# Eight one-hot pairs in the ring of the sums, and small products of four pairs together

### What is the reference?

```python
e = jnp.einsum('ehd,hd->eh', act, att)
m = jax.ops.segment_max(e, dst, num_segments=n)
p = jnp.exp(e - m[dst])
denom = jax.ops.segment_sum(p, dst, num_segments=n)
alpha = p / (denom[dst] + 1e-16)
out = jax.ops.segment_sum(alpha[..., None] * xl[src], dst, num_segments=n)
```

### What was edited?

The ring of one-hot pairs has eight slots where it had four: slots 4 to 7 lie in the room of an earlier tile, which becomes larger for it. TensorE sums the rows of four pairs and after them the small products of these four pairs, and the slots come free after these. The loops of all three engines take eight pairs a turn, and sixteen columns are read into registers for a turn. The middle range ends at pair 20, the last seven pairs stand behind the loops.

```diff
--- before.py
+++ after.py
@@ -41,7 +41,8 @@
 WARMING = 10
 SLOTS = 3
 LINED = 160
-RANGES = ((0, 4), (4, 24), (24, PAIRS))
+RANGES = ((0, 4), (4, 20), (20, PAIRS))
+ROUND = 8
 XR_BANKS = (4, 2, 3)
 UP_BANKS = ((5, 0), (6, 1), (5, 0), (3, 0)) + ((4, 4),) * (NB - 4)
 DOWN_BANKS = (0, 3)
@@ -194,7 +195,8 @@
         msg = sb("msg", [P, 2, 2 * ROW])
         weighted = msg[:, :, 0:W2]
         scratch = sb("scratch", [P, 4 * HID])
-        onehotT = sb("onehotT", [BN, SLOTS, 2, P])
+        turned_room = sb("turned_room", [P, 4 * 2 * BN])
+        onehotT = turned_room[0:BN, 0:SLOTS * 2 * P].rearrange("p (s u e) -> p s u e", s=SLOTS, u=2)
         q_max = sb("q_max", [P, NQ])
         q_scale = sb("q_scale", [P, NQ])
         stats = sb("stats", [BN, 2, 6])
@@ -230,7 +232,10 @@
         passed = ty[:, 40:40 + 2 * STEPS].rearrange("p (g s) -> p g s", g=2)
         tile_no = ty[:, 400:400 + STEPS]
         chosen = ty[:, 600:600 + 2 * STEPS].rearrange("p (g s) -> p g s", g=2)
-        wide_onehot = ty[:, 0:8 * BN].rearrange("p (s u n) -> p s u n", s=4, u=2)
+        def wide_onehot(slot):
+            room = ty if slot < 4 else turned_room[:, :]
+            return room[:, slot % 4 * 2 * BN:(slot % 4 + 1) * 2 * BN].rearrange("p (u n) -> p u n", u=2)
+
         sum_distance = att_row[:, 0:2 * BN].rearrange("p (u n) -> p u n", u=2)
         inside = ty[:, 40:40 + STEPS]
         inside2 = ty[:, 40 + STEPS:40 + 2 * STEPS]
@@ -247,7 +252,7 @@
         rel_pair = ty[0:PAIRS, 0:P].bitcast(mybir.dt.bfloat16)
         apart = ty[0:BN, P:5 * P].rearrange("p (s e) -> p s e", s=2)
         rel_inside = ty[:, 600:600 + STEPS]
-        run_room = onehotT[0:H].rearrange("p s u e -> p (s u e)")
+        run_room = turned_room[0:H, :]
         turned = run_room[:, 0:4 * PAIRS].rearrange("p (a q) -> p a q", a=4)
         run_l = run_room[:, 4 * PAIRS:5 * PAIRS + 1]
         run_r = run_room[:, 5 * PAIRS + 1:6 * PAIRS + 2]
@@ -338,7 +343,7 @@
 
         def parts_at(i, s):
             at = s * PARTS * 2
-            return in_bytes(parts_all)[:, bass.ds(at if i is None else i * (8 * PARTS * 2) + at, PARTS * 2)].bitcast(bf16)
+            return in_bytes(parts_all)[:, bass.ds(at if i is None else i * (2 * ROUND * PARTS * 2) + at, PARTS * 2)].bitcast(bf16)
 
         def group_at(base, i, g, words, span=4):
 
@@ -647,20 +652,21 @@
 
             def sum_onehots(i, g):
 
-                number = g if i is None else 4 * i + g
+                number = g if i is None else ROUND * i + g
                 at = 2 * g * WORD
                 k = g if g < 4 else g // 2 + 2
+                made = k if i is None else ROUND // 2 * i + k
                 if k:
-                    act.wait_ge(sum_onehot, k if i is None else 2 * i + k)
+                    act.wait_ge(sum_onehot, made)
                 for u in range(2):
-                    rel_one = row_at(rel_all, at + u * WORD if i is None else i * (8 * WORD) + at + u * WORD, 1)
+                    rel_one = row_at(rel_all, at + u * WORD if i is None else i * (2 * ROUND * WORD) + at + u * WORD, 1)
                     done = nc.scalar.activation(sum_distance[:, u, :], count_row[:, 0:BN], ACT.Abs, bias=rel_one, scale=-1.0)
                 done.then_inc(sum_apart, 1)
-                act.wait_ge(sum_apart, k + 1 if i is None else 2 * i + k + 1)
-                if i is not None or g >= 4:
-
-                    act.wait_ge(step_summed, number - 3)
-                nc.scalar.activation(wide_onehot[:, g % 4, :, :], sum_distance, ACT.Relu, bias=1.0,
+                act.wait_ge(sum_apart, made + 1)
+                if i is not None or g >= ROUND:
+
+                    act.wait_ge(step_summed, number - ROUND + 1)
+                nc.scalar.activation(wide_onehot(g % ROUND), sum_distance, ACT.Relu, bias=1.0,
                                      scale=-1.0).then_inc(sum_onehot, 1)
 
             for g in range(4):
@@ -699,9 +705,9 @@
             sum_onehots(None, 13)
             middle_parts(2)
             sum_onehots(None, 15)
-            with act.Fori(0, PAIRS // 4 - 4) as i:
-                sum_onehots(i, 17)
-                sum_onehots(i, 19)
+            with act.Fori(0, (PAIRS - 2 * ROUND) // ROUND) as i:
+                for g in range(2 * ROUND + 1, 3 * ROUND, 2):
+                    sum_onehots(i, g)
             sum_onehots(None, PAIRS - 2)
 
             act.wait_ge(shares_in, 1)
@@ -1117,13 +1123,15 @@
 
             def weigh_source(i, g):
                 if g % 2 == 0 and g >= 4:
-                    nc.vector.tensor_tensor(wide_onehot[:, g % 4, :, :],
+                    if g >= ROUND:
+                        dve.wait_ge(step_summed, (g if i is None else ROUND * i + g) - ROUND + 1)
+                    nc.vector.tensor_tensor(wide_onehot(g % ROUND),
                                             count_row[:, 0:BN].unsqueeze(1).broadcast_to([P, 2, BN]),
-                                            group_at(rel_all, i, g, 2).unsqueeze(2).broadcast_to([P, 2, BN]), ALU.is_equal)
+                                            group_at(rel_all, i, g, 2, ROUND).unsqueeze(2).broadcast_to([P, 2, BN]), ALU.is_equal)
 
                 def part(base, words):
                     at = g * 2 * words * WORD
-                    return row_at(base, at if i is None else i * (8 * words * WORD) + at, 2 * words)
+                    return row_at(base, at if i is None else i * (2 * ROUND * words * WORD) + at, 2 * words)
 
                 rows = part(arena[:, :], ROW).rearrange("p (u f) -> p u f", u=2)[:, :, 0:HID].rearrange(
                     "p u (h d) -> p u h d", h=H)
@@ -1144,7 +1152,6 @@
 
             def weigh_four(first):
                 for g in range(first, first + 4):
-                    dve.wait_ge(step_summed, g - 3)
                     weigh_source(None, g)
 
             below_max(0)
@@ -1169,13 +1176,10 @@
             weigh_four(12)
             leave_last(2)
             dve.wait_ge(exp_done, 3)
-            with dve.Fori(0, PAIRS // 4 - 4) as i:
-                for g in range(16, 20):
-
-                    dve.wait_ge(step_summed, 4 * i + g - 3)
+            with dve.Fori(0, (PAIRS - 2 * ROUND) // ROUND) as i:
+                for g in range(2 * ROUND, 3 * ROUND):
                     weigh_source(i, g)
-            for g in range(PAIRS - PAIRS % 4, PAIRS):
-                dve.wait_ge(step_summed, g - 3)
+            for g in range(PAIRS - PAIRS % ROUND, PAIRS):
                 weigh_source(None, g)
 
 
@@ -1546,26 +1550,32 @@
                 mm(bank[n][:, :], zeros_bf[:, 0:P], zeros_bf, start=True, stop=True)
 
             def sum_rows(i, g, slot, columns):
-                pe.wait_ge(weighted_ready, g + 1 if i is None else 4 * i + g + 1)
+                pe.wait_ge(weighted_ready, g + 1 if i is None else ROUND * i + g + 1)
                 if g < 4:
 
                     pe.wait_ge(sum_onehot, g + 1)
                 elif slot % 2:
-                    pe.wait_ge(sum_onehot, g // 2 + 3 if i is None else 2 * i + g // 2 + 3)
+                    pe.wait_ge(sum_onehot, g // 2 + 3 if i is None else ROUND // 2 * i + g // 2 + 3)
                 for u in range(2):
-                    mm(sums_all[:, bass.ds(columns[u], HID)], wide_onehot[:, slot, u, :], step_part(i, g, u, arena[:, :], ROW)[:, 0:HID],
+                    mm(sums_all[:, bass.ds(columns[u], HID)], wide_onehot(slot)[:, u, :], step_part(i, g, u, arena[:, :], ROW)[:, 0:HID],
                        start=False, stop=True, skip_group_check=True)
 
             def step_part(i, g, u, base, words):
                 at = (2 * g + u) * words * WORD
-                return row_at(base, at if i is None else i * (8 * words * WORD) + at, words)
+                return row_at(base, at if i is None else i * (2 * ROUND * words * WORD) + at, words)
 
             def sum_parts(i, g, slot, columns):
                 for u in range(2):
                     last = mm(bank[5][0:BN, bass.ds(columns[u] >> 3, PARTS)],
-                              wide_onehot[:, slot, u, :].bitcast(bf16).rearrange("p (n w) -> p n w", w=2)[:, :, 1],
+                              wide_onehot(slot)[:, u, :].bitcast(bf16).rearrange("p (n w) -> p n w", w=2)[:, :, 1],
                               parts_at(i, 2 * g + u), start=False, stop=True, skip_group_check=True)
                 last.then_inc(step_summed, 1)
+
+            def sum_several(i, first, begin, end, columns):
+                for u in range(begin, end):
+                    sum_rows(i, first + u, (first + u) % ROUND, columns[2 * u:2 * u + 2])
+                for u in range(begin, end):
+                    sum_parts(i, first + u, (first + u) % ROUND, columns[2 * u:2 * u + 2])
 
             columns = columns_of(0, 8)
             for u in range(4):
@@ -1576,16 +1586,14 @@
             for n in (1, 2):
                 first, last = RANGES[n]
                 pe.wait_ge(parts_ready, n + 1)
-                with pe.Fori(0, (last - first) // 4) as i:
```

(17 more changed lines are left out.)

### What did one profiled run look like?

How to read it: one execution, slowest core, us unless ns; L and a number is a source line. 1 busy time by engine, 2 the same in 40 slices (tenths; PEclk the granted TensorE clock), 3 DMA queues, 4 the chain that set the end, 5 groups by cost and what they waited for, 6 DMA issues and landing times.

```text
span 618.5 us, 8430 instructions
## 1 busy us (share of the span) xinstructions
PE 547.8 (89%) x2295; PEld 385.7 (62%) x2296; DVE 490.8 (79%) x929; ACT 216.3 (35%) x468; POOL 170.3 (28%) x188
## 2 busy tenths in 40 slices
PE   7999987889898888872999999669889999999996
PEld 6888856667666565651788888235546555555552
DVE  4875789798988985458898786799979999999833
ACT  0114544555454533323655543022313122221210
POOL 0000777777777777760000000000000000000000
PEclk9999999898999999996799999788979999999999
DMA  8972455555555443430000499500001111011112
GB/s 283 346 212 55 124 162 165 171 171 161 160 151 144 130 119 105 109 97 0 2 0 0 97 255 211 201 0 2 0 1 33 33 35 33 1 33 34 34 33 66
DMA packets 37479, 61.39 MB, mean 99 GB/s; under 512 B 5176, under 2 KB 27305, under 8 KB 37453
## 3 DMA queue, kind: packets, MB, share of 16 engines
q1 hardware_dynamic: 29485, 38.96, 22.0%
q0 software_dynamic: 7968, 22.11, 13.3%
HBM read 50.31 MB, written 10.75 MB: 99 GB/s over the span
## 4 chain that ended last, share of the span: by engine, by line
PE 50%; POOL 22%; DVE 12%; issue 8%; DMA 5%; ACT 1%; SPq 0%; ACTq 0%; DVEq 0%
POOL arena L516 22%; PE psum L1556 13%; PE psum L1623 11%; PE psum L1643 8%; PE psum L1347 6%; PE psum L1603 5%; DMA arena<-xl_table,idx 5%; PE psum L1363 1%; PE psum L1612 1%; PE psum L1565 1%; DVE arena L884 1%; DVE arena L876 1%; DVE arena L885 1%; DVE arena L886 1%; DVE q_max L873 1%
## 5 line engine op out<-in xcount | busy, mean ns | idle before, releaser
L516 POOL DMA_INDIRECT arena<-xl_table,idx x166 | 160.3, 966 | 62.8 <-issue 48.1
L1453 PE MATMUL psum<-arena,slide 128*128 (+1 forms) x332 | 103.4, 393 | 13.7 <-DMA arena<-xl_table,idx 12.9
L1448 PE MATMUL psum<-xr_all,onehotT 125*128 x332 | 102.4, 390 | 0.1
L1623 PE MATMUL psum<-arena 128*125 128x352 f32 x320 | 99.5, 470 | 1.8 <-ACT arena L727 1.8
L1001 DVE SCALAR_TENSOR_TENSOR msg<-psum,att_row 128x512 f32<-128x512 f32 x83 | 57.0, 687 | 42.4 <-PE psum L1453 41.4
L1556 PE MATMUL psum<-arena,scratch 128*125 (+1 forms) x332 | 88.6, 406 | 1.1 <-DVE arena L1130 0.9
L1623 PEld LDWEIGHTS psum<-arena 128*125 128x125 f32 x320 | 61.4, 192 | 40.8 <-issue 7.6
L524 POOL TENSOR_TENSOR r_y<-r_a,r_half 125x1 f32<-125x1 f32 x10 | 5.8, 583 | 277.4 <-DVE r_a L1244 277.4
L1453 PEld LDWEIGHTS psum<-arena,slide 128*128 128x128 f32 x332 | 60.4, 191 | 34.4 <-issue 17.1
L594 ACT ACTIVATE scratch<-psum,part_no 125x256 f32<-125x256 f32 x83 | 39.0, 470 | 95.6 <-PE psum L1438 93.3
L1448 PEld LDWEIGHTS psum<-xr_all,onehotT 125*128 125x128 f32 x332 | 57.6, 192 | 10.5 <-issue 0.4
(11 more groups left out here) (224 smaller groups left out, 691.7 us busy)
## 6 DMA issues: line engine op xcount, KB each, us to landing
arena<-xT SPq DMA_DIRECT2D x5, 1000.0 KB, 9.9
arena<-x SPq DMA_DIRECT2D x9, 512.0 KB, 9.5
arena<-x SPq DMA_DIRECT2D x1, 4480.0 KB
out<-arena SPq DMA_DIRECT2D x10, 448.0 KB
arena<-gu_table SPq DMA_DIRECT2D x1, 2816.0 KB, 37.6
arena<-xl_table,idx POOLq DMA_INDIRECT x166, 2.8
arena<-f_gu SPq DMA_DIRECT2D x5, 512.0 KB, 5.1
gu_table<-arena SPq DMA_DIRECT2D x5, 512.0 KB, 4.0
```

What stands on the lines that cost most here:

```text
L516: nc.gpsimd.indirect_dma_start(out=gathered[:, s, :], out_offset=None, in_=xl_table[:, :], in_offset=bass.IndirectOffsetOnAxis(ap=idx[:, s ...
L1448: mm(messages_at(g)[:, u * HID:(u + 1) * HID], onehotT[:, g % SLOTS, u, :], xr_all[0:BN, bass.ds(columns[u], HID)], start=True, stop=False)
L1453: last = mm(messages_at(g)[:, u * HID:(u + 1) * HID], ident, row_at(arena[:, :], at if i is None else i * (2 * SPAN * ROW * WORD) + at, HI ...
L1623: last = mm(bank[5 + half][0:BN, 0:INTER], xqT[:, k, :], gu_sb[:, k, half * INTER:(half + 1) * INTER], start=(k == 0), stop=(k == KC - 1))
```

### How long did it take before?

| | |
|---|---|
| time, median of 3 runs | 619.09 us (618.34 to 620.46) |
| profiled execution, its time and its span | 620.31 us, span 618.5 us |
| granted TensorE clock, mean | 0.961 |
| TensorE busy, share of the span | 89% |
| VectorE busy | 79% |
| ScalarE busy | 35% |
| rows of the sums (TensorE, 332 records) | 296.4 to 387.0 us |
| weighing of the rows (VectorE, 83) | 0.686 us each |
| one-hot of an even pair (VectorE) | 0.418 us each |
| one-hot of an odd pair (ScalarE) | two steps of 0.39 us and one of 0.41 us |
| granted clock, 290 to 300 us and 300 to 392 us | 0.50 and 1.00 |

### What was expected?

TensorE was taken to set the pace, without a gap, in the stage of the sums; savings of 2.6, 0.8 and 0.5 us, 3.9 us in all, were to reach the end: 615.2 us, range 612.8 to 618.8.

### Faster or slower?

Change in run time: -0.72%.

The kernel with the change takes 615.71 us (median of 5 runs, 615.33 to 616.88) where the kernel before took 619.09 us (618.34 to 620.46, 5 runs). The ratio is 0.9928, 95% interval 0.9903 to 0.9952: it is faster, by 3.4 us between the medians.

What follows compares the result with a forecast made beforehand.

Steps and rivals of the forecast that it cites:

- Grouping: TensorE in the sums: four pairs with small products together take 3.99 us instead of 4.12, 2.6 us over 20 groups.
- Turns of the loop: TensorE's loop in the sums: a turn costs 0.07 to 0.15 us; half of 20 turns go, about 0.8 us.
- The larger ring: Start of the sums: VectorE's 1.32 us wait for slot 0 goes, TensorE stood idle 0.93 us behind it; counted 0.5.
- VectorE's work on the bf16 parts of the third range: VectorE's 3.4 us of work on the third range gives back part of the larger ring's gain, leaving 0.5 us.
- The danger named: Sequencer starves TensorE at turns of the loop: 0.7 us lost for ten turns or so, 622 us; slower 0.08.

### Why was the prediction right?

The forecast was 615.2 us, the measured time 615.71. The cause of the gain is the one that was forecast: TensorE's own sequence in the stage of the sums is shorter. From the first small products (the bf16 ones) to the end of the sums it took 85.40 us before (85.54 in a second trace) and 81.09 us after, 4.31 us less. The terms came out with other sizes than in the forecast, whose sum was 3.9 us. They were measured in one order, the loops first, then the ring, then the grouping; in another order they may differ, which was not run.

- **Grouping, forecast 2.6 us (0.13 us for each group of four pairs): right in size in the loop, halved in the sum.** With the ring and the loops of eight but the small products of each pair right behind its rows, four pairs took 4.126 us; with the small products of four pairs together they take 3.982 us, 0.144 us less, 2.03 us between pair 20 and pair 76. Over the whole stretch the grouping is worth only 1.05 us (82.14 against 81.09). The last seven pairs add 0.24 us, but 1.22 us are lost up to pair 20: pair 12 begins 1.14 us late (the profile shows 0.99 us of idle time), pair 20 0.25 us and pair 4 0.38 us, less what the grouping saves between them. The 0.38 us are no effect of the grouping, for TensorE's code up to there is the same. The column load ahead of pair 4 began 7.4 us behind the memset that ends the maxima in both traces, but the first small products at 9.01 us in the one and, with less work at half clock, at 8.00 us in the other, where the load was no longer hidden. Without these 0.38 us the grouping would be worth 1.4 us, an estimate from the two traces.
- **Turns of the loop, forecast 0.8 us (half as many turns, each as dear): undersized.** With only the loops changed, four pairs took 4.126 us instead of 4.233 and no turn could be seen any more from pair 20 on: 1.49 us between pair 20 and pair 76, 1.4 us in all (84.00 against 85.40, and 84.01 in a second trace). The turn at pair 12 cost 0.71 us, and the head gained nothing. The step that failed is that a turn has a fixed price. Its price is the part of the column load that the sequencer's lead does not cover. In loops of four pairs the load of eight columns (0.59 us) and 0.3 us behind it needed 0.88 us, and at the turn at 341.62 us in the kernel before the sequencer was 0.75 us ahead of the point at which the rows could have begun, so the turn cost 0.13 us. In loops of eight the load of sixteen needs 1.4 us, and in the steady loop the sequencer is 1.9 us ahead (2.0 in the changed kernel); at pair 12 it was not, and there the turn cost 0.71 us. Two loads of eight in a turn of eight pairs cost nothing in the steady loop either. Why the lead grows farther into the loop, and only in the longer turns, was not separated.
- **The larger ring, forecast 0.5 us: undersized.** Added to loops of eight it shortened the head up to pair 20 from 18.82 to 16.95 us, 1.87 us, and nothing behind it (57.77 and 57.78 us from pair 20 to pair 76). Two effects make it up. VectorE begins its one-hots ahead of the first small products instead of waiting 1.32 us for them, so pair 4 begins 1.08 us sooner after them. And VectorE, and with it the sequencer, is earlier against TensorE: at pair 12 the column load starts 2.05 us ahead of the rows instead of 1.40, so the 0.71 us at this turn vanish, which the forecast did not have. VectorE's work on the bf16 parts of the third range, which was to eat the gain up, fits into the lead there. In the loop TensorE never waited for a one-hot.
- **The danger named, that the sequencer can't feed eight small products and sixteen column loads: it happened, at the first three turns and not at ten.** In the trace they cost 0.38 us at pair 4, 1.14 at pair 12 and 0.25 at pair 20; each time the rows began 0.3 us behind the end of the column load. Only the loops of eight, without groups, cost 0.71 us at pair 12, so the load of sixteen columns was part of it without the grouping. At pair 12 TensorE stood idle 0.99 us although the weighing of this pair had begun 2.3 us earlier (312.15, 314.48). The sequencer had waited for the weighing of pair 11 until 310.8 us, needed 0.16 us for each of the eight small products that TensorE runs 0.06 us apart, started to load the sixteen columns only at 313.1 us, behind the small products' first start at 312.89, and the load took 1.11 us. With the columns in two loads of eight the gap is 0.37 us and the stretch 80.30 us, 0.79 us shorter than after; of this 0.37 us are there at pair 4, where the shorter load is hidden. Farther into the loop the eight small products start 0.06 us apart, as was read from those ahead of the loops, and nothing starves.

So three terms of 1.4, 1.86 and 1.05 us stand where 0.8, 0.5 and 2.6 were forecast, 4.3 against 3.9. The mechanisms were the right ones, but that the total is so close is luck: the errors have opposite signs. Groups of two in the old ring, without the other parts, shortened the stretch by 0.93 us and gave no difference in time that could be measured (ratio 0.9996, 0.9976 to 1.0016).

How much of the stretch reaches the time is less well known than the stretch: 4.31 us there, 3.4 us between the medians. The stretches ahead of it and behind it differ by up to 3 us between two traces of the kernel before, at unchanged code. The kernel with only the loops had 1.4 us less in its stretch and a time that was 1.0 us more than that of before (ratio 1.0017, 1.0003 to 1.0032); that was not explained.

### What carries over to other kernels?

When TensorE is busy without a gap, read the distances between starts: here 0.09 us behind each return from bf16 products of 25 columns to fp32 rows and 0.1 us at each turn of a loop were hidden under 100% busy time. Small products that stand together pay for the return once, but they also run out faster than the sequencer can issue them (0.06 us apart against 0.16 here), so whatever it has to do next, such as loading registers at the head of a turn, should be short or placed behind long work. A larger ring was worth what the consumer waited at the start, which can be read from the first wait for a free slot (1.1 us here), and the stall at a turn that the earlier start then covered (0.7 us); it gave nothing where the producer was faster anyway.

### What did the runs show of the hardware?

- A load of eight column registers took TensorE's sequencer 0.59 us and one of sixteen 1.11 us, and the first matmul came 0.3 us after it; it was free where the sequencer was that far ahead (2.0 us in the steady loop after). Where it wasn't, the profile named a VectorE weighing that had ended 1.65 us before (0.99 us at pair 12) and 0.87 us before (0.22 us at pair 4).
- Ahead of a bf16 matmul of 25 columns the sequencer's register work took 0.16 us, while eight such matmuls, once issued, started 0.06 us apart. The sequencer waited for a semaphore of VectorE to 310.8 us and reached the next column load only 2.3 us later.
- Eight bf16 matmuls of 25 columns, each with its own weights of 125 columns, started 0.06 us apart (0.59 us for all, the last with 0.18). The Trainium skill, "TensorE: Matmul & The Clock Gate", section "LDWEIGHTS (loading the stationary operand)", gives the number of columns divided by 1.2 as the ns of a weight load, 104 ns for 125 columns; the trace does not agree, for eight such loads in a row would then set a distance of 0.10 us.
- The clock did not rise at the same point of the same work: the stretch from the memset that ends the maxima to the first small products took 8.14 and 8.49 us in two traces of the kernel before, 9.08 and 8.42 us in two of the kernel with only the loops, with a granted clock of 0.50 (1.2 GHz) for most of it and 1.00 (2.4 GHz) behind it. The rise came 6.4 and 7.1 us behind the memset in the first two, 8.3 and 7.0 us in the other two. The Trainium skill, "TensorE: Matmul & The Clock Gate", section "What's actually happening", says that the warm-up differs from run to run; by that rule, the traces agree.
